# First sequence of an attention and expert kernel: query rows cleared ahead of the input, value buffer zeroed by ScalarE, second bf16 parts rounded by ScalarE

## The edit

The clearing of the query rows moves from behind the statistics to VectorE's start. ScalarE writes the zeros of `vx[0]`, and GpSimd waits for that ahead of the other constants. The two `split` pieces of unit 0 keep only the first remainder; the second parts become activations of ScalarE (`second`) and the third parts stay on VectorE as pieces of their own (`third`), behind both first remainders. The row loads of unit 0 go in another order.

```diff
-FIRST_ROW_ORDER = (0, 3, 5, 1, 4, 2)
+FIRST_ROW_ORDER = (0, 3, 1, 4, 5, 2)
 PREPARE = [
     (-72, ("load",)), (-60, ("stats", 0)), (-58, ("ln", 0)), (-52, ("xT", 0)), (-48, ("q",)), (-45, ("qsplit",)),
-    (-43, ("k",)), (-40, ("ksplit",)), (-24, ("v",)), (-57, ("xb",)),
+    (-43, ("k",)), (-42, ("second", 0)), (-40, ("ksplit",)), (-39, ("second", 1)), (-38, ("third", 0)), (-37, ("third", 1)),
+    (-24, ("v",)), (-57, ("xb",)),
...
                       .then_inc(copied[bank], 1)
-                    second_and_third(engine, op, lambda n: parts[:, 3 * j + n, :], qk_rest[:, j, :], parts_ready[j])
                     return
...
             def other_constants():
+                pool.wait_ge(vx_zeroed, 1)
                 for n in range(2):
-                    gp.memset(vx_wide[n][:], 0.0)
-                    pool.drain()
+                    if n:
+                        gp.memset(vx_wide[n][:], 0.0)
+                        pool.drain()
...
+            act.wait_ge(consts_ready, 1)
+            sc.activation(vx_wide[0][:], zeros[:, 0:1].to_broadcast(list(vx_wide[0].shape)), ACT.Copy)\
+              .then_inc(vx_zeroed, 1)
...
+                    if kind == "second":
+                        j = piece[1]
+                        wait_copied(act, ("qk"[j],), unit)
+                        sc.activation(parts[:, 3 * j + 1, :], qk_rest[:, j, :], ACT.Copy).then_inc(parts_ready[j], 1)
...
             ve.memset(negparts[:], 0.0)
+            ve.memset(qx[0].bitcast(U32), 0)
...
-                        if (piece, unit) == (("ln", 0), OWN):
-                            ve.memset(qx[0].bitcast(U32), 0)
+                    if kind == "third":
+                        j = piece[1]
+                        dve.wait_ge(parts_ready[j], 2)
+                        ve.tensor_tensor(parts[:, 3 * j + 2, :], qk_rest[:, j, :], parts[:, 3 * j + 1, :], ALU.subtract)\
+                          .then_inc(parts_ready[j], 1)
```

More of the change, by code:

```diff
@@ L534, in two_layers @@
         rows_fixed = sem("rows_fixed")
+        vx_zeroed = sem("vx_zeroed")
         ones_rows = [sem(f"ones_rows{s}") for s in range(2)]
```

## The computation

```python
x = L0_attn_x                                    # 8 sequences x 512 tokens x 128
x = x + attn0(layernorm(x), w_qkv, w_proj, b_proj)   # 16 heads of 8: softmax(q k^T / sqrt 8) v
x = x + experts(layernorm(x), Wr, br, W1, b1, W2, b2)  # 8 experts, top 1, capacity 512 over ALL tokens
x = x + attn1(layernorm(x), Wq, bq, Wk, bk, Wv, bv, Wo, bo)
x = x + gated_ffn(layernorm(x), w_gate, w_up, w_down)  # inputs of each product in blocks of 16, FP4 grid
```

## The kernel as it stood

| what (slowest core of the profiled execution) | value |
|---|---|
| span of the profiled execution | 516.0 us |
| median of 3 timed runs | 515.63 us |
| spans of the 8 cores | 511.3 to 516.0 us |
| PE busy | 470.0 us, 91% |
| DVE busy | 437.2 us, 85% |
| ACT busy | 351.5 us, 68% |
| POOL busy | 196.1 us, 38% |
| start of the normalisation (DVE, L719) | 7.38 us |
| first product of scores (PE, L1278) | 19.70 us |

### Profiler output for the unedited kernel

How to read it: one execution, slowest core, us unless ns; L and a number is a source line. 1 busy time by engine, 2 the same in 40 slices (tenths; PEclk the granted TensorE clock), 3 DMA queues, 4 the chain that set the end, 5 groups by cost and what they waited for, 6 DMA issues and landing times. The chain is left out here.

```text
span 516.0 us, 9655 instructions; the slowest of 8 cores (511.3 to 516.0 us)
## 1 busy us (share of the span) xinstructions
PE 470.0 (91%) x3081; PEld 148.6 (29%) x3081; DVE 437.2 (85%) x613; ACT 351.5 (68%) x735; POOL 196.1 (38%) x384
## 2 busy tenths in 40 slices
PE   6789989998999999999999999999999678999975
PEld 3122222232232232223222222222334532212433
DVE  5699998999899889889988998999995548983486
ACT  3028888788888878887888788788786111887321
POOL 5836233624644172355318334711027131110123
PEclk9799999999999999999999999999999979999999
DMA  1423311032012103201420311031000004000000
GB/s 41 97 56 114 80 39 32 8 85 65 6 44 74 43 3 90 50 22 30 112 59 3 82 45 36 18 78 43 3 8 6 1 21 103 4 1 3 1 1 20
DMA packets 25921, 20.99 MB, mean 41 GB/s; under 512 B 8392, under 2 KB 23440, under 8 KB 25872
## 3 DMA queue, kind: packets, MB, share of 16 engines
q1 hardware_dynamic: 24912, 19.59, 15.6%
q10 hardware_dynamic: 960, 0.79, 0.7%
HBM read 4.43 MB, written 0.26 MB: 9 GB/s over the span
## 5 line engine op out<-in xcount | busy, mean ns | idle before, releaser
L1521 DVE TENSOR_REDUCE negmax<-ps_s 128x2 f32<-128x1024 f32 x288 | 339.7, 1212 | 25.6 <-PE ps_s L1270 24.0
L1077 ACT ACTIVATE prob<-ps_ring 128x512 f32<-128x512 f32 x576 | 306.2, 604 | 59.8 <-PE ps_ring L1274 54.2
L1274 PE MATMUL ps_ring<-qkx 64*128 64x512 bf16 x576 | 184.6, 383 | 16.4 <-DVE negmax L1521 10.5
L1292 PE MATMUL ps_pv<-prob,vx 128*32 128x512 f32 (+1 forms) x1256 | 156.0, 573 | 1.4 <-ACT prob L1077 1.1
L1278 PE MATMUL ps_s<-qkx 64*128 64x512 bf16 x288 | 112.1, 389 | 4.9 <-DMA qkx<-parts 3.5
L1270 PE MATMUL ps_s<-qkx 64*128 64x512 bf16 x288 | 109.3, 379 | 0.0
L1274 PEld LDWEIGHTS ps_ring<-qkx 64*128 64x128 bf16 x576 | 41.7, 93 | 192.1 <-DVE negmax L1521 76.8
L686 POOL TENSOR_TENSOR negparts<-negmax,one 128x16 bf16<-128x16 f32 (+1 forms) x40 | 8.5, 212 | 171.0 <-DVE negmax L1521 158.6
L1212 PE MATMUL ps_pv<-zeros,identb 128*128 128x512 bf16 x140 | 40.7, 419 | 8.7 <-POOL identb L909 2.6
L1087 ACT ACTIVATE negT<-ps_ring 64x128 bf16<-64x128 bf16 (+1 forms) x38 | 10.3, 270 | 42.2 <-PE ps_ring L1315 41.4
L1292 PEld LDWEIGHTS ps_pv<-prob,vx 128*32 128x32 f32 x1256 | 25.7, 108 | 42.2 <-issue 35.4
(11 more groups left out here) (270 smaller groups left out, 438.9 us busy)
## 6 DMA issues: line engine op xcount, KB each, us to landing
qkx<-parts SPq DMA_DIRECT2D x204, 64.0 KB, 2.0
x_before<-in_x SPq DMA_DIRECT2D x8, 256.0 KB, 3.2
qkx<-negT SPq DMA_DIRECT2D x72, 8.0 KB
w_sb<-in_w SPq DMA_DIRECT2D x2, 512.0 KB
qkx<-zeros SPq DMA_DIRECT2D x28, 32.0 KB, 1.9
qkx<-parts ACTq DMA_DIRECT2D x12, 64.0 KB, 2.3
raw<-in_wd SPq DMA_DIRECT2D x1, 176.0 KB, 4.6
bqk<-in_bk SPq DMA_DIRECT2D x8, 0.1 KB
```

What stands on the lines that cost most here:

```text
L1077: sc.activation(prob[:, b % P_RING, hh, :], ps_side[bank], ACT.Exp).then_inc(copied[bank], 1)
L1274: te.matmul(ps_side[bank], kx[slot][rows, h2, P * kt:P * (kt + 1)], qx[slot][rows, h2, :], start=True, stop=True).then_inc(filled[bank], 1)
L1292: last = te.matmul(ps_pv[SQUARE * hh:SQUARE * (hh + 1), cols], window(unit % 2, kt, HG * g + hh), prob[:, b % P_RING, hh, cols], start=(g ...
L1521: ve.tensor_reduce(negmax[:, unit % 2, u + 1 - PAIR:u + 1], ps_s[pair_place(unit, u)][:], X, ALU.max, negate=True).then_inc(max_done, 1)
```

## Measured

The kernel needs nearly the same time, 0.44% less.

| | before | after |
|---|---|---|
| timed, slowest core, 8 runs each | 517.26 us (515.15 to 517.96) | 514.84 us (512.34 to 516.04) |
| ratio of the times | | 0.9956, 95% interval 0.9935 to 0.9978 |
| spans of the 8 cores, profiled run | 511.3 to 516.0 us | 508.6 to 512.8 us |
| first scores, mean of the 8 cores | 19.51 us | 17.29 us |
| eighth pair of scores, mean of the 8 cores | 28.34 us | 25.73 us |

The three runs of the kernel before that were known at first lay low: with five more its median is 517.26 us instead of 515.63. The ratio makes 2.3 us of it, with 1.1 to 3.4 us in the interval; against the 515.63 us that were known the measured time looks like almost nothing.

What follows compares the result with a forecast made beforehand. It took the chain before the first scores, where nothing overlaps, as the bound. 2.4 us off the first scores (clearing included) and 0.6 us of clock sum to 3.0 us, giving 512.6 us, range 511.2 to 514.3.

Steps and rivals of the forecast that it cites:

- faster by over 0.5%: Outcome band for the whole kernel's time; given chance 0.58, against 0.38 for within 0.5% and 0.04 for slower.
- The clearing stood in the way by 0.65 us: Before the first scores: query rows cleared before the input lands, normalisation and all behind it start about 0.65 us sooner.
- The strongest way to the other side: At the start: early clearing delays GpSimd's constants, useless products start up to 1.7 us later, clock stays low; near 517 us.
- The parts shorten until the issue of the row loads binds, 2.4 us in all: Query and key parts: last done near 14.15 us, six loads issue-bound; first scores 2.4 us sooner, earlier clearing included.
- The clock at the first scores, counted as 0.6 us: First score pairs: shorter TensorE idle, near 1.7 us, may save all or none of 1.5 us at half speed; counted 0.6.
- What the chain loses, the rest loses: After the first scores: TensorE and VectorE nearly full, nothing waits for a fixed moment, so the chain's gain should carry through.
- 515.63 us as the time before: Base of the whole kernel's forecast, known from three runs, from which the 3.0 us drop was subtracted.

## Looking back

### Why the prediction missed

The prediction was 512.6 us with a range of 511.2 to 514.3 us; measured were 514.84 us, outside it, and 0.44% less than before where "faster by over 0.5%" had the largest chance. The mechanism was right. What failed was the time that it subtracted from, and the assumption that a gain in every core shows undisturbed in the slowest. Of the 2.2 us between forecast and median, 1.6 us are that base (515.63 against 517.26 us) and 0.6 us the drop itself (3.0 us counted, 2.4 us between the medians, 2.6 us on the mean core).

**Main cause of the measured gain.** The chain ahead of the first scores, in which nothing overlaps, became 2.25 us shorter: from the start of the input's statistics to the first scores 15.82 us before and 13.57 us after. Two parts of the change carry it. Clearing the query rows ahead of the input, alone, gave 0.67 us (15.15 us); second parts on ScalarE with the new order of loads, without the early clearing, gave 1.58 us (14.24 us), on the six of eight cores that ran the query projection at full speed. Their sum is 2.25 us. A quicker clock behind the first scores adds 0.4 us on the mean core. The same change with the value buffer still zeroed by GpSimd left a mean core span of 510.2 us against 510.4, and with the old order of loads 13.64 us instead of 13.57: neither brings anything measurable.

**The clearing stood in the way by 0.65 us.** Right: 0.67 us. The strongest way to the other side, that the early clearing delays GpSimd's constants and the useless products, did not happen: they started at 2.62 us in both kernels, beside the 1.76 us clearing. But with the normalisation earlier, useless products that ran until 7.90 us held the transposes behind it, on one core of eight after the change; its first scores came 0.4 us later than the others'.

**The parts shorten until the issue of the row loads binds, 2.4 us in all.** Right in mechanism, 0.15 us too large. The last part was ready 3.0 us sooner, the six loads left back to back in 3.98 us and the scores gained 2.25 us. The loads were counted at 0.6 us each; they started 0.65 to 0.8 us apart, so the last left at 15.4 us instead of the 15.1 us counted. What I had not read is why one rounding took 1.59 us and the other 0.48 us. It was waiting: it ended 0.27 us after GpSimd's fill, and with that fill moved away alone it took 0.48 us while the other one took 1.24 us, ending 0.28 us after a GpSimd selection. The Trainium skill, "SBUF — State Buffer", section "SBUF: two separate sides", says that VectorE in a 2-port mode and GpSimd lock a shared port pair for a whole instruction and the loser fully blocks. The trace agrees, in both places; that the rounding runs in such a mode is shown by nothing else here. The same section says that a VectorE instruction with two inputs in SBUF is held only by a GpSimd instruction that reads SBUF; the trace agrees in so far as VectorE's two subtractions took 1.47 us together with GpSimd's 1.81 us fill beside the first, and 1.47 us where that fill stood elsewhere.

**The clock at the first scores, counted as 0.6 us.** Right for five of eight cores and 0.2 us too large in the mean; its derivation was wrong. TensorE ran at half speed (granted clock 0.50, the 1.2 GHz level) after 3.5 us idle, and the first pairs of score products came 1.50 us apart instead of 1.13 us, which the prediction added up to 1.5 us on the slowest core before it counted 0.6 us. With 28 instead of 16 useless products and the chain untouched, the first scores to the eighth pair took 8.40 us on every core, where before it was 9.00 us on five, 8.82 us on one and 8.40 us on two: 0.4 us in the mean. VectorE's statistics of the next sequence stand between the row maxima that it takes of these scores, and hide most of the slow products. The change got the same 8.40 us, on seven of eight cores, with a shorter idle time of 1.89 us. Its clock did fall later, to a mean of 0.75 over the first 3 us, at no cost up to the eighth pair.

**What the chain loses, the rest loses.** Right: in the mean of the cores 2.6 us at the eighth pair of scores, 2.5 us at the 24th of 27 transposes of outputs near 400 us, and 2.6 us in the span (513.0 to 510.4 us, over the timed runs).

**The step that failed: 515.63 us as the time before, and a range of 3.1 us about its difference.** The metric is the slowest of 8 cores, and in about half of the runs one core falls behind the others late, in the second layer. In the profiled run before, core 7 took 516.0 us with a mean clock of 0.983 and core 0 took 513.2 us with 0.993, though they were 0.1 us apart at that transpose. The windows view at 416 us (length, then busy time of TensorE, its weight loads, VectorE, ScalarE and GpSimd, TensorE clock, DMA share, GB/s) has core 7 first and core 0 second:

```profile
416.00:422.00 6.00, 4.51 (x8) 1.54 (x6) 0.75 (x1) 1.85 (x3) 0.61 (x1) 0.56 0.00 0
```

```profile
416.00:422.00 6.00, 4.27 (x18) 2.17 (x19) 2.99 (x4) 1.97 (x3) 2.19 (x3) 1.00 0.09 20
```

In it lie the key and query projections of the second layer, again core 7 first:

```profile
417.65 2.05 PE L1389 MATMUL ps_s<-xT,wk 128*128 128x512 f32 x2 [0.89 <-ACT xT L1109]
419.49 1.91 PE L1389 MATMUL ps_s<-xT,wq 128*128 128x512 f32 x2
```

```profile
416.86 1.10 PE L1389 MATMUL ps_s<-xT,wk 128*128 128x512 f32 x2 [0.88 <-ACT xT L1109]
417.79 1.02 PE L1389 MATMUL ps_s<-xT,wq 128*128 128x512 f32 x2
```

At a clock of 0.56 against 1.00 they took twice as long, and TensorE's next products started at 422.27 us on core 7 and at 419.69 us on core 0: 2.6 us of the 2.8 us between the two. In the profiled runs of all eight kernels, 64 cores, four had these projections at half clock (2.04 or 2.05 us for the keys): the slowest core before, the slowest after, and the slowest with 28 useless products and with the old order of loads. Each of the four took 2.0 to 2.1 us more than the next slowest core of its run. In the other four profiled runs no core had it, and the slowest core was 0.0 to 0.9 us above the next.

Over 39 runs of the kernel before, 21 had a core with a mean clock of 0.984 or less, and their median is 517.74 us; the other 18 have 515.89 us. After, four of six runs had one: 515.79, 514.04, 515.64 and 516.04 us; the two without had 512.34 and 512.56 us. The split by the slowest core's span says the same: none of the 39 runs has it between 514.1 and 515.1 us; the 15 below have a median time of 515.5 us, the 24 above 517.6 us. Like against like, by the clock, the change is worth 2.0 us in the first kind and 3.4 us in the second, the latter from two runs only. The three runs that I subtracted from, 515.15, 517.41 and 515.63 us, look like two of the kind without and one of the kind with such a core. So 512.6 us was a forecast of the good kind of run, and the median of all runs is not that. The list of cores before (511.3 to 516.0 us, above the median of 515.63 us that was taken as the base) had shown it: the range should have covered both kinds. From 517.26 us the same drop and range would have given 514.3 us and 512.8 to 515.9 us. The forecast drop of 3.0 us lies within the measured interval of 1.1 to 3.4 us.

What decides whether a core draws the low clock at 416 us stays open: TensorE's idle times among the products just before, 1.17 and 0.74 or 0.75 us, are the same on core 7 and on core 0.

### What to carry to other kernels

In a stretch where nothing overlaps, take each instruction that has two durations for the same shape (here 1.59 and 0.48 us) and look what the other engines are in when the long one ends; moving the work to an engine that doesn't wait is worth more than moving what it waits for, as the wait goes to the next instruction. After shortening a chain look for the queue that binds next: here six DMA issues in 3.98 us ate 0.8 us of the 3.0 us by which the parts came sooner. Where the time is the slowest of several cores, split the runs by the cores' clocks before taking a median of three as the base, and use a milestone on all cores for effects under half a per cent.

### What I had not expected of the hardware

- A shorter chain exposes the clock at the projections. With the clearing in its old place, 5 of 32 cores in four kernels ran the query projection slowly (1.39 to 2.08 us instead of 1.12 us); with the early clearing none of 32 did. In the kernel before such a core lost 0.2 us to the first scores; with the parts split between two engines two of them lost 1.1 and 1.7 us. So the early clearing may guard the second half of the change, but why is not shown. The length of TensorE's wait for the normalisation alone does not decide: the five slow cores waited 0.98 to 1.32 us, eight others waited 1.37 to 1.80 us and had quick projections.
- The early clearing has a price of its own. The twelve useless products at the start took 4.0 to 5.3 us, on any kernel; where they took 5.3 us they ended at 7.90 us. With the early clearing this held the transposes and the first load by 0.1 to 0.5 us on 9 of 32 cores, with the late clearing on none of 32 by more than 0.04 us. Fewer of these products were not tried.
- A VectorE clearing of 1.76 us beside GpSimd's clearings and selections held neither: GpSimd's first two selections took 0.29 us each in both kernels. A subtraction does hold a selection: in the kernel before GpSimd's last one started 0.02 us behind VectorE's 0.69 us subtraction and took 1.63 us, where the kernel after has 1.09 us for it with none beside it.
